# A decoder layer on eight cores: GpSimd's splits placed behind VectorE's subtractions, and six weight pieces moved

## Chip, cores and metric

The kernel runs on all 8 cores of one Trainium2 chip. Each core computes its own 4 of the 32 batch entries; nothing passes between cores. The metric is the device time of the slowest core in microseconds, as a median over runs.

## The reference

One decoder layer in float32 on `x` (32, 56, 128) with a context `ctx` (32, 1500, 96), each of its three parts followed by a residual and a layer normalization. Cut to what matters:

```python
x = layernorm(x + self_attention(x))          # 16 heads of 8, 4 groups of keys, causal
q = (x @ Wq); k = ctx @ Wk; v = ctx @ Wv      # 8 heads of 64, 1500 keys
p = softmax(q k^T * 64**-0.5)
x = layernorm(x + (p v) @ Wo + bo)
scores = softmax(x @ gate_w); top 2 of 8 experts
y = sum over experts of weight * (silu(x @ w_gate) * (x @ w_up)) @ w_down
x = layernorm(x + y + the same with a shared expert)
```

## The kernel before

A core has four batches of 56 queries; the batches are paired for the parts that take 112 rows at once. The prologue does the self-attention of the first pair, that of the second pair ends in the first batch. Then come the four batches of the cross-attention, each in twelve steps of 125 keys, and last the expert stage with 18 units.

Float32 products are made of parts: an operand is rounded to a `hi` part and the rest, `lo`, is subtracted out, and TensorE multiplies hi by hi, lo by hi and hi by lo. So at a step it runs three matmuls for the scores (lines 637 to 639 of the profile), and three for the sums with the values (652 to 654). ScalarE takes the exponential of two steps twice, once into `p_hi` and once into `p_whole` (816, 818), and VectorE subtracts one from the other into `p_lo` (932): 6 subtractions a batch, 24 in all, each of 125x896 elements with both inputs in SBUF. VectorE also takes 12 row maxima for the next batch out of PSUM (924).

The context and the weights are split between ScalarE and GpSimd. A piece is loaded by SP, ScalarE copies it into its `hi` part (720), GpSimd subtracts that from the raw piece into its `lo` part (1080 for the context in key layout, `ct_lo`, three pieces a batch; 1086 for the context in value layout, `v_lo`, three a batch; 1092 for the expert weights, nine pieces, `gu_lo` for pieces 0 to 5 and `wd_hl` for 6 to 8). A raw buffer is loaded again when GpSimd has left it: SP waits for the split. The weight pieces have two raw halves, so piece i is asked for when piece i - 2 is split.

The order of everything is one list that `schedule()` writes. Each engine walks it and does its own items, in order; semaphores do the rest. An item `("w", 5)` is a copy on ScalarE, a split on GpSimd and a load of piece 7 on SP. In the list (n, t) is step t of batch n, both counted from 0; the text speaks of the first to the fourth batch. `("lo", n, u)` is a `p_lo`. It stands one odd step behind the exponentials it needs.

GpSimd has other small work: the two operations of `rstd` for a normalization (1060, 1062), which wait for VectorE's `mv` and are waited for by `x_ln` (906), and `x_rows` behind it (1075). The second normalization of the first pair falls into the first steps of the fourth batch: `Y` (947), `stats2` (900, 902), `rstd`, `x2` (906), then the transpose `X2T` on TensorE (580), which starts the routing to the experts.

Of the kernel before, what the change touches and what calls it, by code (L numbers as in the profile page):

```python
# [17 lines left out]
B = B_ALL // CORES  # L18
# [42 lines left out]
def schedule():  # L61
# [29 lines left out]
    for k in range(2, MAXES):  # L91
# [12 lines left out]
    after = {(3, 0): [("Y", 0, 0)], (3, 1): [("Y", 0, 1)], (3, 2): [("Y", 0, 2), ("stats2", 0)], (3, 4): [("x2", 0)],  # L104
             (3, 5): [("X2T", 0)], (3, 7): [("logits", 0)], (3, 9): [("gate", 0, 0)], (3, 10): [("gate", 0, 1)],
             (3, 11): [("gate", 0, 2)]}
    weights = {(0, 0): 2, (0, 5): 3, (0, 9): 4, (1, 3): 5, (1, 8): 6, (2, 3): 7, (2, 7): 8}
    for n in range(B):
        for t in range(STEPS):
            add(("scores", n, t))  # L110
            if t == 4 and n:
                add(("save", n - 1))
            if t % 2:
                add(("exp", n, t // 2))
            add(*lane.get((n, t), ()))
            if (n, t) in weights:
                add(("w", weights[n, t]))
            if t % 2 and t >= 3:
                add(("lo", n, t // 2 - 1))
            elif n and t == 1:  # L120
                add(("lo", n - 1, USES - 1))
            add(*after.get((n, t), ()))
            if n + 1 < B:
                first, count = sum(paces[n][:t]), sum(paces[n][t:t + 1])
                add(*(("max", n + 1, k) for k in range(first, first + count)))

            if t == 5:
                add(("sums", n, 0))
            if t >= 5 or t < 4 and n:
                add(("sums", n, t - 4) if t >= 5 else ("sums", n - 1, NT - 4 + t))  # L130
            if t == 0 and 0 < n < B - 1:
                add(("ct", n + 1, 2))
            if (n, t) == (0, 2):
                add(("ct", 1, 2))
            if t in (6, 8) and n + 2 < B:
                add(("ct", n + 2, (6, 8).index(t)))
            if t == 11 and n + 1 < B:
                add(("v", n + 1, 0))
            if t in (1, 5) and n:
                add(("v", n, 1 + t // 5))  # L140


    def unit(m):
# [37 lines left out]
def bass_decoder_layer(nc, x_t, x_n, ctx_n, ctx_t, s_w, s_wp_t, s_bias, x_wqk, x_wvo, gate_w, w_all, consts, out):  # L181
    with ExitStack() as ctx:
# [860 lines left out]
        def _(pool):  # L1043
# [8 lines left out]
            for k, (ap, value) in enumerate(((bits(ct_hi[CX:CX + 1, 0, :]), 1.0), (bits(ct_hi[CX:CX + 1, 1, :]), 1.0),  # L1052
                                             (vo_prod[CX:CX + 1, :, 0:C], 0.0), (vo_prod[CX:CX + 1, :, C:C + 1], 1.0))):
                fill(ap, value).then_inc(rows_set, 1)
                pool.wait_ge(rows_set, k + 1)

            def inverse(k, p):

                pool.wait_ge(mv_set, k)
                ptt(rstd[p][:, 0:1], mv[p][:, 1:2], eps[:, :], ALU.add).then_inc(ve_set, 1)  # L1060
                pool.wait_ge(ve_set, k)
                ptt(rstd[p][:, 1:2], rstd[p][:, 0:1], nhalf[:, :], ALU.pow).then_inc(rstd_set, 1)
# [13 lines left out]

            def split_ct(item, n, c):
                s, cols = n % 2, slice(c * CHUNK, (c + 1) * CHUNK)
                pool.wait_ge(cthi_set, CHUNKS * n + c + 1)
                ptt(ct_lo[:, s, cols], ct_raw[0:CX, c, :], bits(ct_hi[0:CX, s, cols]), ALU.subtract)\  # L1080
                    .then_inc(ctlo_set, 1)

            def split_v(item, n, part):
                s, tiles = n % 2, slice(part * V_TILES, (part + 1) * V_TILES)
                pool.wait_ge(vhi_set, V_PARTS * n + part + 1)
                ptt(v_lo[0:KT, s, tiles, :], v_raw[:, tiles, :], bits(v_hi[0:KT, s, tiles, 0:CX]), ALU.subtract)\  # L1086
                    .then_inc(vlo_set, 1)
# [93 lines left out]
```

## Time and profile before

| | us |
|---|---|
| median of 3 runs | 156.93 (155.79 to 158.3) |
| profiled execution | 157.02 |
| span of its slowest core, core 7 | 155.2 (others 151.6 to 154.7) |
| TensorE busy in it | 137.7 |
| VectorE busy | 105.8 |
| ScalarE busy | 90.5 |
| GpSimd busy | 66.7 |

The rows below are all of core 7, in microseconds from the start of its span. The prologue lasts to about 41 us, the first batch to 58, the second to 77, the third to 97, the fourth to 119, and the expert stage to the end. PE is TensorE, DVE VectorE, ACT ScalarE, POOL GpSimd. In a timeline a row is one instruction, or several of one form in a row ("x3"), with its start and its length; an idle time of the engine ahead of it stands in brackets, with the engine and line that ended it. Matmul lengths overlap, so idle time, not busy time, tells where TensorE stood. An instruction that has begun and cannot go on is shown as a longer one, not as idle time.

### The profile page before, as it was taken

What the parts mean: (1) busy time and instruction counts of PE and PEld (TensorE: products, weight loads), DVE (VectorE), ACT (ScalarE), POOL (GpSimd) and SP (SyncE); (2) the same over time, 40 slices, a digit from 0 to 9 for tenths busy, and PEclk for the clock granted to TensorE, in tenths of its full rate; (3) what the DMA queues carried; (4) which work ended last, traced back from release to release, by engine and by line L of the source; (5) the groups of instructions that cost most, each with busy time, mean ns of one, the idle gap of its engine ahead of it and who ended that gap; (6) DMA issues with size and microseconds to landing.
All of it is one profiled execution on the core that took longest, in us unless ns stands there. A gap on an engine that the chain in (4) does not pass through costs nothing.

```text
span 155.2 us, 2209 instructions; the slowest of 8 cores (151.6 to 155.2 us)
## 1 busy us (share of the span) xinstructions
PE 137.7 (89%) x735; PEld 104.9 (68%) x735; DVE 105.8 (68%) x224; ACT 90.5 (58%) x161; POOL 66.7 (43%) x73
## 2 busy tenths in 40 slices
PE   6499998999797999988989999997999978999960
PEld 2365655763475878866868788886887857868840
DVE  0316516599379893699896989387658597698542
ACT  3041663487299459785969768867578523444420
POOL 8904407146879635837376493435440001401001
PEclk9999999999999999999999999999999999999997
DMA  4999832004565330413340002200000000000000
GB/s 82 203 241 197 193 144 72 0 0 104 152 175 176 106 87 12 108 43 99 105 151 0 0 0 65 87 0 0 0 0 0 4 0 2 0 2 4 15 0 15
DMA packets 4819, 10.26 MB, mean 66 GB/s; under 512 B 676, under 2 KB 2900, under 8 KB 4808
## 3 DMA queue, kind: packets, MB, share of 16 engines
q1 hardware_dynamic: 4520, 9.78, 24.3%
q10 hardware_dynamic: 288, 0.35, 1.1%
q8 instruction: 6, 0.10, 0.3%
q14 instruction: 5, 0.04, 0.1%
HBM read 10.01 MB, written 0.11 MB: 65 GB/s over the span
## 4 chain that ended last, share of the span: by engine, by line
PE 60%; DVE 23%; DMA 4%; issue 4%; POOL 3%; ACT 3%; POOLq 0%; ACTq 0%; DVEq 0%
DVE mx L924 6%; PE ps_a L616 6%; PE ps_u L652 5%; PE ps_u L654 5%; PE ps_u L653 5%; DVE p_lo L932 4%; DMA sw<-in_s_w 4%; PE ps_b L637 4%; PE ps_b L638 4%; PE ps_b L639 4%; DVE r_ln L947 3%; PE ps_b L695 2%; PE ps_a L670 2%; PE ps_a L672 2%; PE ps_a L671 2%
## 5 line engine op out<-in xcount | busy, mean ns | idle before, releaser
L924 DVE TENSOR_REDUCE mx<-ps_a 112x1 f32<-112x500 f32 x48 | 30.8, 670 | 8.4 <-PE ps_a L616 8.2
L932 DVE TENSOR_TENSOR p_lo<-p_whole,p_hi 125x896 fp32r<-125x896 f32 x24 | 31.0, 1295 | 5.2 <-ACT p_whole L818 5.2
L816 ACT ACTIVATE p_hi<-ps_b 125x896 fp32r<-125x896 f32 x24 | 22.1, 920 | 18.6 <-PE ps_b L639 18.4
L818 ACT ACTIVATE p_whole<-ps_b 125x896 f32<-125x896 f32 x24 | 21.9, 913 | 0.0
L1080 POOL TENSOR_TENSOR ct_lo<-ct_raw,ct_hi 96x500 fp32r<-96x500 f32 x12 | 15.8, 1322 | 9.6 <-ACT ct_hi L720 9.6
L616 PE MATMUL ps_a<-ct_hi,xq_hi 96*112 96x500 f32 x48 | 18.5, 413 | 1.6 <-DVE mx L924 1.4
L652 PE MATMUL ps_u<-p_hi,v_hi 125*97 125x448 f32 x48 | 18.3, 382 | 0.7 <-DVE p_lo L932 0.7
L1086 POOL TENSOR_TENSOR v_lo<-v_raw,v_hi 125x384 fp32r<-125x384 f32 x12 | 13.1, 1096 | 12.4 <-ACT v_hi L720 12.4
L637 PE MATMUL ps_b<-xq_hi,ct_hi 97*125 97x448 f32 x48 | 17.9, 373 | 0.0
L638 PE MATMUL ps_b<-xq_lo,ct_hi 96*125 96x448 f32 x48 | 17.7, 368 | 0.0
L654 PE MATMUL ps_u<-p_hi,v_lo 125*96 125x448 f32 x48 | 17.6, 366 | 0.0
L653 PE MATMUL ps_u<-p_lo,v_hi 125*97 125x448 f32 x48 | 17.5, 365 | 0.0
L639 PE MATMUL ps_b<-xq_hi,ct_lo 96*125 96x448 f32 x48 | 17.5, 365 | 0.0
L1060 POOL TENSOR_TENSOR rstd<-mv,eps 112x1 f32<-112x1 f32 x6 | 3.0, 497 | 32.2 <-DVE mv L902 32.2
L1092 POOL TENSOR_TENSOR gu_lo<-w_raw,gu_hi 128x768 fp32r<-128x768 f32 x6 | 11.2, 1863 | 12.9 <-ACT gu_hi L720 12.8
L831 ACT ACTIVATE p_s<-ps_a 112x256 f32<-112x256 f32 x18 | 6.9, 385 | 12.9 <-PE ps_a L672 12.8
L616 PEld LDWEIGHTS ps_a<-ct_hi,xq_hi 96*112 96x112 f32 x48 | 8.2, 174 | 6.7 <-issue 5.5
L1092 POOL TENSOR_TENSOR wd_hl<-w_raw,wd_hl 128x768 fp32r<-128x768 f32 x3 | 7.8, 2608 | 7.7 <-ACT wd_hl L720 7.7
L695 PE MATMUL ps_b<-wd_hl,v_hi 128*112 128x256 f32 x36 | 10.4, 341 | 0.4 <-DVE v_lo L1018 0.4
L637 PEld LDWEIGHTS ps_b<-xq_hi,ct_hi 97*125 97x125 f32 x48 | 8.9, 186 | 2.7 <-ACT xq_hi L720 0.5
L1013 DVE SCALAR_TENSOR_TENSOR ct_raw<-ps_a,wt,p_s 112x256 f32<-112x256 f32 x16 | 7.7, 482 | 4.2 <-ACT p_s L831 3.9
L638 PEld LDWEIGHTS ps_b<-xq_lo,ct_hi 96*125 96x125 f32 x48 | 9.0, 188 | 1.0
(216 smaller groups left out, 286.4 us busy)
## 6 DMA issues: line engine op xcount, KB each, us to landing
w_raw<-in_w_all SPq DMA_DIRECT2D x9, 384.0 KB, 4.0
ct_raw<-in_ctx_t SPq DMA_DIRECT2D x12, 187.5 KB, 6.1
v_raw<-in_ctx_n SPq DMA_DIRECT2D x4, 562.5 KB
p_whole<-in_x_wqk SPq DMA_DIRECT2D x1, 448.0 KB, 8.3
p_whole<-in_x_wvo SPq DMA_DIRECT2D x1, 448.0 KB, 9.7
sw<-in_s_w ACTq DMA_DIRECT2D x1, 256.0 KB, 6.6
cst<-in_consts SPq DMA_DIRECT2D x1, 180.0 KB, 6.8
xt<-in_x_t SPq DMA_DIRECT2D x1, 112.0 KB, 3.2
```

The source lines that it names most:

```text
L616: mm(ps_a[k % 2][0:PT, 0:CHUNK], xq_hi[0:CX, n, r * PT:(r + 1) * PT], ct_hi[0:CX, s, chunk * CHUNK:(chunk + 1) * CHUNK], start=True, stop= ...
L637: mm(dst, ct_hi[:, s, keys], xq_hi[:, n, :], start=True, stop=False)
L638: mm(dst, ct_hi[0:CX, s, keys], xq_lo[:, n, :], start=False, stop=False)
L639: ins = mm(dst, ct_lo[:, s, keys], xq_hi[0:CX, n, :], start=False, stop=True)
L652: mm(ps_u[0:CX + 1, 0:XR], v_hi[0:KT, s, t, :], hi, start=(t == 0), stop=False, skip_group_check=True)
L653: mm(ps_u[0:CX + 1, 0:XR], v_hi[0:KT, s, t, :], lo, start=False, stop=False, skip_group_check=True)
L654: ins = mm(ps_u[0:CX, 0:XR], v_lo[0:KT, s, t, :], hi, start=False, stop=(t == NT - 1), skip_group_check=True)
L816: act_f(p_hi[use % 3][0:KT, :, :], src, ACT.Exp, scale=X_SCALE)
L818: act_f(p_raw[use % 2][0:KT, :, :], src, ACT.Exp, scale=X_SCALE).then_inc(exp_raw, 1)
L924: reduce(mx[:, r, chunk:chunk + 1], ps_a[k % 2][0:PT, 0:CHUNK], AX.X, ALU.max).then_inc(a_max, 1)
L932: tt(p_lo[use % 3][0:KT, :, :], p_raw[use % 2][0:KT, :, :], bits(p_hi[use % 3][0:KT, :, :]), ALU.subtract).then_inc(plo_set, 1)
L1092: ptt(lo, w_source(i), bits(hi), ALU.subtract).then_inc(w_pool, 1)
```

## The change

The list's rule for the splits becomes a table, and `behind_lo` adds a wait. Each split that stands behind the first score step of the first batch now also waits on `plo_set` for the last `p_lo` that stands ahead of it in the list, up to the 19th; piece 6 is left out, and what stands behind the 20th or a later one waits for none. In the table nearly all splits stand at odd steps. Weight pieces 4 and 5 move from steps (0, 9) and (1, 3) to (2, 7) and (2, 9), and pieces 6, 7 and 8 from (1, 8), (2, 3) and (2, 7) to (3, 0), (3, 2) and (3, 6). The orders of TensorE and VectorE stay as they are; those of ScalarE, GpSimd and SP change.

```diff
--- before.py
+++ after.py
@@ -104,7 +104,11 @@
     after = {(3, 0): [("Y", 0, 0)], (3, 1): [("Y", 0, 1)], (3, 2): [("Y", 0, 2), ("stats2", 0)], (3, 4): [("x2", 0)],
              (3, 5): [("X2T", 0)], (3, 7): [("logits", 0)], (3, 9): [("gate", 0, 0)], (3, 10): [("gate", 0, 1)],
              (3, 11): [("gate", 0, 2)]}
-    weights = {(0, 0): 2, (0, 5): 3, (0, 9): 4, (1, 3): 5, (1, 8): 6, (2, 3): 7, (2, 7): 8}
+    weights = {(0, 0): 2, (3, 0): 6, (3, 2): 7, (3, 6): 8}
+    splits = {(0, 3): ("ct", 1, 2), (0, 5): ("w", 3), (0, 7): ("ct", 2, 0), (0, 9): ("ct", 2, 1), (0, 11): ("v", 1, 0),
+              (1, 1): ("v", 1, 1), (1, 3): ("ct", 2, 2), (1, 5): ("v", 1, 2), (1, 7): ("ct", 3, 0), (1, 9): ("ct", 3, 1),
+              (1, 11): ("v", 2, 0), (2, 1): ("v", 2, 1), (2, 3): ("ct", 3, 2), (2, 5): ("v", 2, 2), (2, 7): ("w", 4),
+              (2, 9): ("w", 5), (2, 11): ("v", 3, 0), (3, 1): ("v", 3, 1), (3, 5): ("v", 3, 2)}
     for n in range(B):
         for t in range(STEPS):
             add(("scores", n, t))
@@ -119,6 +123,8 @@
                 add(("lo", n, t // 2 - 1))
             elif n and t == 1:
                 add(("lo", n - 1, USES - 1))
+            if (n, t) in splits:
+                add(splits[n, t])
             add(*after.get((n, t), ()))
             if n + 1 < B:
                 first, count = sum(paces[n][:t]), sum(paces[n][t:t + 1])
@@ -128,16 +134,6 @@
                 add(("sums", n, 0))
             if t >= 5 or t < 4 and n:
                 add(("sums", n, t - 4) if t >= 5 else ("sums", n - 1, NT - 4 + t))
-            if t == 0 and 0 < n < B - 1:
-                add(("ct", n + 1, 2))
-            if (n, t) == (0, 2):
-                add(("ct", 1, 2))
-            if t in (6, 8) and n + 2 < B:
-                add(("ct", n + 2, (6, 8).index(t)))
-            if t == 11 and n + 1 < B:
-                add(("v", n + 1, 0))
-            if t in (1, 5) and n:
-                add(("v", n, 1 + t // 5))
 
 
     def unit(m):
@@ -1054,6 +1050,13 @@
                 fill(ap, value).then_inc(rows_set, 1)
                 pool.wait_ge(rows_set, k + 1)
 
+            def behind_lo(item):
+
+                place = SCHEDULE.index(item)
+                lows = sum(s[0] == "lo" for s in SCHEDULE[:place])
+                if place > PROLOGUE and lows <= USES * (B - 1) + 1 and item[:2] != ("w", 6):
+                    wait(pool, plo_set, lows)
+
             def inverse(k, p):
 
                 pool.wait_ge(mv_set, k)
@@ -1076,18 +1079,21 @@
 
             def split_ct(item, n, c):
                 s, cols = n % 2, slice(c * CHUNK, (c + 1) * CHUNK)
+                behind_lo(item)
                 pool.wait_ge(cthi_set, CHUNKS * n + c + 1)
                 ptt(ct_lo[:, s, cols], ct_raw[0:CX, c, :], bits(ct_hi[0:CX, s, cols]), ALU.subtract)\
                     .then_inc(ctlo_set, 1)
 
             def split_v(item, n, part):
                 s, tiles = n % 2, slice(part * V_TILES, (part + 1) * V_TILES)
+                behind_lo(item)
                 pool.wait_ge(vhi_set, V_PARTS * n + part + 1)
                 ptt(v_lo[0:KT, s, tiles, :], v_raw[:, tiles, :], bits(v_hi[0:KT, s, tiles, 0:CX]), ALU.subtract)\
                     .then_inc(vlo_set, 1)
 
             def split_w(item, i):
                 hi, lo = w_parts(i)
+                behind_lo(item)
                 pool.wait_ge(w_hi_set, i + 1)
                 ptt(lo, w_source(i), bits(hi), ALU.subtract).then_inc(w_pool, 1)
                 if i == 0:
```

GpSimd in the second batch, before: from the first of its three value splits to the second context split for the fourth batch.

```order
L1086 TENSOR_TENSOR v_lo<-v_raw,v_hi 125x384 [waits vhi_set]
L1080 TENSOR_TENSOR ct_lo<-ct_raw,ct_hi 96x500 [waits cthi_set]
L1086 TENSOR_TENSOR v_lo<-v_raw,v_hi 125x384 [waits vhi_set]
L1092 TENSOR_TENSOR gu_lo<-w_raw,gu_hi 128x768 [waits w_hi_set]
L1086 TENSOR_TENSOR v_lo<-v_raw,v_hi 125x384 [waits vhi_set]
L1080 TENSOR_TENSOR ct_lo<-ct_raw,ct_hi 96x500 [waits cthi_set]
L1092 TENSOR_TENSOR wd_hl<-w_raw,wd_hl 128x6x128 [waits w_hi_set]
L1080 TENSOR_TENSOR ct_lo<-ct_raw,ct_hi 96x500 [waits cthi_set]
```

And after, from the same value split to the first two of the third batch; the waits on `plo_set` are new.

```order
L1091 TENSOR_TENSOR v_lo<-v_raw,v_hi 125x384 [waits vhi_set,plo_set] x2
L1084 TENSOR_TENSOR ct_lo<-ct_raw,ct_hi 96x500 [waits cthi_set,plo_set]
L1091 TENSOR_TENSOR v_lo<-v_raw,v_hi 125x384 [waits vhi_set,plo_set]
L1084 TENSOR_TENSOR ct_lo<-ct_raw,ct_hi 96x500 [waits cthi_set,plo_set] x2
L1091 TENSOR_TENSOR v_lo<-v_raw,v_hi 125x384 [waits vhi_set,plo_set] x2
```

The two weight pieces, 5 and 6, have left this stretch, and the context split that stood between the first two value splits has moved behind the second.

GpSimd at the end of the third and in the fourth batch, before (`rstd0` is the second normalization of the first pair, `g8` belongs to the routing):

```order
L1086 TENSOR_TENSOR v_lo<-v_raw,v_hi 125x384 [waits vhi_set]
L1092 TENSOR_TENSOR wd_hl<-w_raw,wd_hl 128x6x128 [waits w_hi_set]
L1086 TENSOR_TENSOR v_lo<-v_raw,v_hi 125x384 [waits vhi_set] x2
L1060 TENSOR_TENSOR rstd0<-mv0,eps 112x1 [waits mv_set]
L1062 TENSOR_TENSOR rstd0<-rstd0,nhalf 112x1 [waits ve_set]
L1086 TENSOR_TENSOR v_lo<-v_raw,v_hi 125x384 [waits vhi_set]
L1100 TENSOR_TENSOR g8<-euler,g8 112x8 [waits lane_free0]
```

And after:

```order
L1098 TENSOR_TENSOR gu_lo<-w_raw,gu_hi 128x768 [waits w_hi_set,plo_set] x2
L1091 TENSOR_TENSOR v_lo<-v_raw,v_hi 125x384 [waits vhi_set,plo_set]
L1098 TENSOR_TENSOR wd_hl<-w_raw,wd_hl 128x6x128 [waits w_hi_set]
L1091 TENSOR_TENSOR v_lo<-v_raw,v_hi 125x384 [waits vhi_set,plo_set]
L1098 TENSOR_TENSOR wd_hl<-w_raw,wd_hl 128x6x128 [waits w_hi_set,plo_set]
L1063 TENSOR_TENSOR rstd0<-mv0,eps 112x1 [waits mv_set]
L1065 TENSOR_TENSOR rstd0<-rstd0,nhalf 112x1 [waits ve_set]
L1091 TENSOR_TENSOR v_lo<-v_raw,v_hi 125x384 [waits vhi_set]
L1098 TENSOR_TENSOR wd_hl<-w_raw,wd_hl 128x6x128 [waits w_hi_set]
L1106 TENSOR_TENSOR g8<-euler,g8 112x8 [waits lane_free0]
```

Five weight pieces, 4 to 8, now stand in this stretch, where before there was one; piece 7 stands directly ahead of `rstd0`.

ScalarE at the same place, before, from its copy of piece 8 on (the `xq_hi` of one row takes the row maxima of the next batch):

```order
L720 ACTIVATE wd_hl<-w_raw 128x6x128 [waits w_ld0]
L816 ACTIVATE p_hi1<-ps_b0 125x896 [waits pv_done,b_full]
L818 ACTIVATE p_whole<-ps_b0 125x896 [waits plo_set]
L720 ACTIVATE xq_hi<-side 1x448 [waits lane_full0]
L816 ACTIVATE p_hi2<-ps_b1 125x896 [waits pv_done,b_full]
L818 ACTIVATE p_whole<-ps_b1 125x896 [waits plo_set]
L720 ACTIVATE v_hi<-v_raw 125x4x96 [waits pv_done,v_ld]
L816 ACTIVATE p_hi0<-ps_b0 125x896 [waits pv_done,b_full]
L818 ACTIVATE p_whole<-ps_b0 125x896 [waits plo_set]
L720 ACTIVATE v_hi<-v_raw 125x4x96
L816 ACTIVATE p_hi1<-ps_b1 125x896 [waits pv_done,b_full]
```

And after, from its copy of piece 5 on:

```order
L716 ACTIVATE gu_hi<-w_raw 128x768 [waits w_ld1]
L716 ACTIVATE xq_hi<-side 1x448 [waits lane_full0]
L812 ACTIVATE p_hi2<-ps_b1 125x896 [waits pv_done,b_full]
L814 ACTIVATE p_whole<-ps_b1 125x896 [waits plo_set]
L716 ACTIVATE v_hi<-v_raw 125x4x96 [waits pv_done,v_ld]
L716 ACTIVATE wd_hl<-w_raw 128x6x128 [waits w_ld0]
L812 ACTIVATE p_hi0<-ps_b0 125x896 [waits pv_done,b_full]
L814 ACTIVATE p_whole<-ps_b0 125x896 [waits plo_set]
L716 ACTIVATE v_hi<-v_raw 125x4x96
L716 ACTIVATE wd_hl<-w_raw 128x6x128 [waits w_ld1]
L812 ACTIVATE p_hi1<-ps_b1 125x896 [waits pv_done,b_full]
L814 ACTIVATE p_whole<-ps_b1 125x896 [waits plo_set]
```

Pieces 5, 6 and 7 stand between the exponentials, piece 5 ahead of the `xq_hi` row, pieces 6 and 7 each behind a value copy.

## Rows read from the trace of the kernel before

**Rows 1.** TensorE timeline, 66 to 112 us: rows behind an idle time, and line 637 once.

```profile
68.19 0.45 PE L616 MATMUL ps_a<-ct_hi,xq_hi 96*112 96x500 f32 x1 [0.42 <-DVE mx L924]
...
72.19 0.45 PE L616 MATMUL ps_a<-ct_hi,xq_hi 96*112 96x500 f32 x1 [0.66 <-DVE mx L924]
...
79.30 0.44 PE L652 MATMUL ps_u<-p_hi,v_hi 125*97 125x448 f32 x1 [0.74 <-DVE p_lo L932]
...
88.53 0.45 PE L616 MATMUL ps_a<-ct_hi,xq_hi 96*112 96x500 f32 x1 [0.28 <-DVE mx L924]
...
99.52 0.37 PE L637 MATMUL ps_b<-xq_hi,ct_hi 97*125 97x448 f32 x1
...
108.51 0.29 PE L580 MATMUL side<-cst,x_ln 112*128 112x112 f32 x1 [0.89 <-DVE x_ln L906]
```

**Rows 2.** VectorE timeline, second and third batch.

```profile
67.38 1.98 DVE L924 TENSOR_REDUCE mx<-ps_a 112x1 f32<-112x500 f32 x3
...
69.27 2.18 DVE L932 TENSOR_TENSOR p_lo<-p_whole,p_hi 125x896 fp32r<-125x896 f32 x1
...
76.97 4.34 DVE L932 TENSOR_TENSOR p_lo<-p_whole,p_hi 125x896 fp32r<-125x896 f32 x2
...
86.35 1.45 DVE L932 TENSOR_TENSOR p_lo<-p_whole,p_hi 125x896 fp32r<-125x896 f32 x1
...
89.62 1.08 DVE L932 TENSOR_TENSOR p_lo<-p_whole,p_hi 125x896 fp32r<-125x896 f32 x1
```

**Rows 3.** GpSimd timeline, second and third batch.

```profile
68.66 1.85 POOL L1092 TENSOR_TENSOR gu_lo<-w_raw,gu_hi 128x768 fp32r<-128x768 f32 x1 [2.52 <-ACT gu_hi L720]
...
76.45 1.85 POOL L1092 TENSOR_TENSOR wd_hl<-w_raw,wd_hl 128x768 fp32r<-128x768 f32 x1 [2.79 <-ACT wd_hl L720]
...
78.26 2.09 POOL L1080 TENSOR_TENSOR ct_lo<-ct_raw,ct_hi 96x500 fp32r<-96x500 f32 x1
...
84.70 1.25 POOL L1080 TENSOR_TENSOR ct_lo<-ct_raw,ct_hi 96x500 fp32r<-96x500 f32 x1
...
85.91 0.93 POOL L1086 TENSOR_TENSOR v_lo<-v_raw,v_hi 125x384 fp32r<-125x384 f32 x1
...
89.15 3.26 POOL L1092 TENSOR_TENSOR wd_hl<-w_raw,wd_hl 128x768 fp32r<-128x768 f32 x1 [2.30 <-ACT wd_hl L720]
...
95.94 2.72 POOL L1092 TENSOR_TENSOR wd_hl<-w_raw,wd_hl 128x768 fp32r<-128x768 f32 x1 [2.65 <-ACT wd_hl L720]
```

**Rows 4.** ScalarE timeline, end of the third batch and start of the fourth.

```profile
95.02 0.85 ACT L720 ACTIVATE wd_hl<-w_raw 128x768 fp32r<-128x768 f32 x1
...
98.06 0.54 ACT L720 ACTIVATE xq_hi<-side 1x448 fp32r<-1x448 f32 x1
...
102.24 0.92 ACT L816 ACTIVATE p_hi<-ps_b 125x896 fp32r<-125x896 f32 x1 [0.99 <-PE ps_b L639]
...
103.85 0.52 ACT L720 ACTIVATE v_hi<-v_raw 125x384 fp32r<-125x384 f32 x1
```

**Rows 5.** VectorE timeline, end of the third batch and start of the fourth.

```profile
98.07 1.54 DVE L932 TENSOR_TENSOR p_lo<-p_whole,p_hi 125x896 fp32r<-125x896 f32 x1 [1.11 <-ACT p_whole L818]
...
102.39 1.09 DVE L932 TENSOR_TENSOR p_lo<-p_whole,p_hi 125x896 fp32r<-125x896 f32 x1
...
106.19 1.06 DVE L932 TENSOR_TENSOR p_lo<-p_whole,p_hi 125x896 fp32r<-125x896 f32 x1
...
107.96 0.41 DVE L906 TENSOR_SCALAR x_ln<-ps_a,mv,rstd 112x128 f32<-112x128 f32 x1 [0.72 <-POOL rstd L1062]
```

**Rows 6.** GpSimd timeline, fourth batch and one row of the expert stage.

```profile
104.45 0.94 POOL L1086 TENSOR_TENSOR v_lo<-v_raw,v_hi 125x384 fp32r<-125x384 f32 x1 [2.19 <-ACT v_hi L720]
...
106.35 0.94 POOL L1060 TENSOR_TENSOR rstd<-mv,eps 112x1 f32<-112x1 f32 x1 [0.95 <-DVE mv L902]
...
128.09 0.19 POOL L1060 TENSOR_TENSOR rstd<-mv,eps 112x1 f32<-112x1 f32 x1 [13.80 <-DVE mv L902]
```

**Rows 7.** The tile `w_raw`: loads, from issue to landing.

```profile
DMA to landing us min/median/max: 3.2/4.0/15.1
```

## The prediction

> **What bounds the kernel now.** I read the TensorE timeline first, for the places where it stands still, then what VectorE and GpSimd do just ahead of each place. From 48 us to the end of the fourth batch TensorE issues matmuls back to back and stands five times, 0.42 + 0.66 + 0.74 + 0.28 + 0.89 = 2.99 us in all [rows 1]. Nothing that this change touches can win more than that; the expert stage that follows holds none of these splits.
>
> Three of the five places have one cause. A `p_lo` subtraction takes 1.08 us alone (at 89.62), and 2.18, 4.34 for two and 1.45 where a split of GpSimd had begun before it [rows 2, 3]. At 69.27 the split of a weight piece had run since 68.66; the subtraction is 1.10 us too long, the maximum behind it comes late, and TensorE stands 0.66. The pair at 76.97 is 2.18 too long (splits at 76.45 and 78.26): 0.74. The one at 86.35 is 0.37 too long (split at 85.91): 0.28. The three maxima at 67.38 beside the same weight split keep 0.66 each (1.98 for three): only the subtraction and the splits shut each other out. The 0.42 at 68.19 falls ahead of the stretched subtraction of 69.27, so it stays. The 0.89 at 108.51 is another chain: VectorE's statistics, GpSimd's two small operations for `rstd`, `x_ln`, then the transpose `X2T` [rows 1, 5, 6].
>
> **The change, part by part.**
>
> *Splits behind a subtraction.* Each split of batches one to three now names the last `p_lo` written ahead of it, and nearly all stand at odd steps, with ScalarE's copy behind that step's two exponentials. The wait itself will seldom decide, because ScalarE's copy ends after the named subtraction; what moves the splits is the later copy and the weight pieces that leave. Followed through the second batch: the weight split of 68.66 gives way to a context split, 1.25 us alone (at 84.70) [rows 3]. Begun at 68.66 at the latest it is over by 69.9, the subtraction ends by about 70.9 instead of 71.45, and most of the 0.66 closes. Of the pair at 76.97 the first meets the end of a context split (0.3 us), and the second begins before the split that now waits for the first: the 0.74 closes. At 85.91 the context split that ran just ahead has left for a later step, so the value split comes sooner against the subtraction: most of the 0.28 closes. The sum is at most 0.66 + 0.74 + 0.28 = 1.68 us. A new meeting is possible in the third batch (the last context split against the subtraction of 89.62). I take 1.6; the bounds are 0 (meetings only change places) and 1.68. Queued behind the waiting splits stand other splits and, in the first batch, `x_rows` of pair 1, which is read only behind the fourth batch. SP's context and value loads wait for these splits, but the copies of what they bring stand at least six steps later. In the first batch TensorE does not stand after 48 us, so its moved pieces are worth nothing either way.
>
> *Pieces 4 and 5 in the third batch.* Piece 4 takes the place that piece 8 has at 95.94, and like it lets the subtraction first and takes 2.72 us, to 98.66 [rows 3]. Piece 5's copy (0.85) now stands ahead of the `xq_hi` copy of 98.06, which then ends at 99.45 instead of 98.60 [rows 4]; the matmul that needs it starts at 99.52 [rows 1]. I cost that at nothing; without this cover it costs up to 0.85.
>
> *Pieces 6, 7 and 8 in the fourth batch.* GpSimd's queue is in order, and piece 7 stands ahead of `rstd` of the second normalization. Today `rstd` begins at 106.35 on a GpSimd that had been idle for 0.95, and `x_ln` and `X2T` follow directly: VectorE waited 0.72 and TensorE 0.89 for it [rows 1, 5, 6]. Splits and subtractions take turns, so the queue from 98.66 on is a sum: the subtraction begun at 98.07 gets its turn, 1.0; piece 5, 1.85; a value split, 0.94; the subtraction of 102.39, 1.08; piece 6, 1.85; a value split, 0.94; piece 7, 1.85; the subtraction of 106.19, 1.08. Together 10.6, so GpSimd is free for `rstd` at 109.25; its first operation takes 0.19 alone (at 128.09) and is through at 109.45, where today it is through at 106.35 + 0.94 = 107.29. That is 2.2 later. A handover from a subtraction to a split gives 0.14 back (89.62 + 1.08 + 1.85 = 92.55, and the split of 89.15 ends at 92.41); three of them make 0.4, which leaves 1.8. Lower bound 0.7: the subtraction of 102.39 finds a gap between two splits and falls out of the sum. Upper bound 2.2: no handover gives anything back. TensorE has nothing to do there, its wait of 0.89 becomes 2.7, and no later place returns it, for the exponentials and subtractions behind it wait for TensorE. ScalarE's three copies of 0.85 fall into idle times such as the 0.99 ahead of 102.24 [rows 4]: nothing, or up to 0.85 if that cover is gone. Piece 8 runs behind `rstd`, and is needed only when the expert stage begins: nothing. SP's loads of pieces 6, 7 and 8 move behind all context and value loads; what they can cost is rival B.
>
> The Trainium skill weighs on one term here. In the trace the weight split of 89.15 had begun 0.47 us ahead of the subtraction of 89.62, and yet it was the split that stood, 3.26 us instead of 1.85, while the subtraction took 1.08 [rows 2, 3]. The page "SBUF — State Buffer" (Who interferes with whom) says that when a VectorE instruction with two SBUF inputs meets a GpSimd instruction that reads SBUF, the one that issues first holds the shared port for its whole length. By that, piece 7 could hold off the subtraction of 106.19, `rstd` would follow 0.2 sooner and the sum below would be 157.0; the row decides, and I keep 1.8.
>
> *Sum.* The profiled execution took 157.02 us (span 155.2 on its slowest core, 1.8 around it), 0.1 over the median of the three runs shown. 157.02 - 1.6 + 1.8 = 157.2.
>
> **The rivals.** *A, the transpose is hardly later.* If no more than the lower bound of 0.7 remains, the gains stand: 157.02 - 1.68 + 0.7 = 156.0, and 155.3 with no cost at all. For it: GpSimd's idle 0.95 ahead of 106.35 is free room. Against: piece 7's copy cannot end before 103.85 + 0.52 + 0.85 = 105.2 [rows 4], and 1.85 from there is 107.1.
>
> *B, slower: the load of piece 7.* SP asks for piece 6 when piece 4 has left its half of `w_raw`, and for piece 7 when piece 5 has, at about 98.66 + 1.0 + 1.85 = 101.5. A weight load takes 4.0 us in the median, 3.2 at the least and 15.1 at the most [rows 7], so it lands at 105.5, while ScalarE stands at its copy from 104.4. That is still in time for piece 7's turn at about 106.3. Each microsecond past 4 from issue to landing delays the copy, and soon `rstd`, by one: with 7 us the landing is 108.5, the copy ends at 109.35, the split at 111.2, `x_ln` comes at about 112.0 instead of 107.96, and the time is 157.02 - 1.6 + 4.0 = 159.4. Against it: the value load ahead of it in the queue is asked for more than a third of a batch earlier.
>
> The skill's page "DMA: Bandwidth & Descriptors" (Anatomy of one DMA) gives a fixed 2.0 us and 436 GB/s for the rest, for loads that GpSimd issues; an estimate from it for 384 KB is 2.9 us, and by it rival B could hardly occur. The rows have 4.0 for loads of this very size, so B keeps its chance.
>
> *C, the gains do not come:* a wait that is already met orders nothing, and the splits meet other subtractions instead. Then some 0.3 is left of the gain, and 157.02 - 0.3 + 1.8 = 158.5. For it: ScalarE's copies, not the waits, set most starts.
>
> **How the numbers follow.** The forecast of 157.2 has a chance of 0.52, A 0.22, B 0.10, C 0.16. The range from 155.3 (A without cost) to 158.9 (C with the upper bound of the cost) leaves out B and little else. A difference under 2%, 3.1 us, can hardly be told from no change in this kernel, whose three runs spread over 2.5 us. Faster than 153.8 would need more than all 2.99 us of rows 1: 0.04. Slower than 160.1 needs B with a landing near 8 us: 0.06. The rest is 0.90.
>
> **What would show it.** In the changed kernel's trace: nearly all `p_lo` rows of the second and third batch at 1.08 to 1.4, and TensorE without its 0.66 and 0.74 there, so that the fourth batch begins about 1.6 us sooner; then a wait of some 2.7 us ahead of the `X2T` transpose, with `rstd` on GpSimd directly behind piece 7. I am wrong if that wait stays near 0.9 (A), if ScalarE stands longer than 1.5 us for a weight load in the fourth batch (B), or if subtractions of 2 us remain in the second and third (C).

## The result, and the profile after

The changed kernel takes 159.12 us in the median (157.25 to 159.99, 21 runs), the kernel before 157.31 us on the same chip: a ratio of 1.0093, 95% interval 1.0066 to 1.012, or about 1.5 us more. The ratio is estimated from the fast runs alone, 16 of the changed kernel's 21, and is not the quotient of the two medians, which lie 1.8 apart. The forecast was 0.2 more. The profiled execution took 157.57 us, with a span of 155.8 on core 0, whose rows follow. Line numbers up to that of `x_ln` are lower by 4 than before: the scores are 633 to 635, the sums 648 to 650, `p_lo` 928, `mx` 920, `X2T` 576, `x_ln` 902; on GpSimd `rstd` is 1063 and 1065, `ct_lo` 1084, `v_lo` 1091, the weight splits 1098.

TensorE's timeline after, the rows that answer to [rows 1], with the first expert matmul:

```profile
66.09 0.45 PE L612 MATMUL ps_a<-ct_hi,xq_hi 96*112 96x500 f32 x1 [0.43 <-DVE mx L920]
...
95.73 0.37 PE L633 MATMUL ps_b<-xq_hi,ct_hi 97*125 97x448 f32 x1
...
106.36 0.42 PE L576 MATMUL side<-cst,x_ln 112*128 112x112 f32 x1 [2.52 <-DVE x_ln L902]
...
108.82 0.57 PE L633 MATMUL ps_b<-xq_hi,ct_hi 97*125 97x448 f32 x1
...
119.42 0.40 PE L666 MATMUL ps_a<-gu_hi,x2t_hi 128*112 128x512 f32 x1
```

The stands of 0.66 and 0.74 are gone, that of 0.28 has shrunk below what the timeline shows; the 0.43 is left, and the 0.89 ahead of `X2T` has become 2.52. From the fourth batch's first score matmul to `X2T` it was 108.51 - 99.52 = 8.99 [rows 1], and is 106.36 - 95.73 = 10.63. Less plain to see is that a score matmul behind it shows 0.57 instead of 0.37, and that the first expert matmul comes 119.42 - 106.36 = 13.06 behind `X2T`. In the profile of before it came 10.42 behind.

VectorE's timeline after, to be read against [rows 2, 5]:

```profile
67.17 1.43 DVE L928 TENSOR_TENSOR p_lo<-p_whole,p_hi 125x896 fp32r<-125x896 f32 x1
...
70.63 1.08 DVE L928 TENSOR_TENSOR p_lo<-p_whole,p_hi 125x896 fp32r<-125x896 f32 x1
...
74.11 1.51 DVE L928 TENSOR_TENSOR p_lo<-p_whole,p_hi 125x896 fp32r<-125x896 f32 x1
75.94 1.09 DVE L928 TENSOR_TENSOR p_lo<-p_whole,p_hi 125x896 fp32r<-125x896 f32 x1 [0.32 <-ACT p_whole L814]
...
85.85 1.08 DVE L928 TENSOR_TENSOR p_lo<-p_whole,p_hi 125x896 fp32r<-125x896 f32 x1
...
102.44 2.65 DVE L928 TENSOR_TENSOR p_lo<-p_whole,p_hi 125x896 fp32r<-125x896 f32 x1
105.80 0.41 DVE L902 TENSOR_SCALAR x_ln<-ps_a,mv,rstd 112x128 f32<-112x128 f32 x1 [0.72 <-POOL rstd L1065]
```

No subtraction of the second and third batch is longer than 1.54 us, where there were 2.18 and 4.34 for two. The long one now stands in the fourth batch, at 102.44.

GpSimd's timeline after, from the last context split to `rstd`, against [rows 3, 6]:

```profile
85.36 2.68 POOL L1084 TENSOR_TENSOR ct_lo<-ct_raw,ct_hi 96x500 fp32r<-96x500 f32 x1 [2.29 <-ACT ct_hi L716]
...
92.21 2.65 POOL L1098 TENSOR_TENSOR gu_lo<-w_raw,gu_hi 128x768 fp32r<-128x768 f32 x1 [3.13 <-ACT gu_hi L716]
95.12 2.39 POOL L1098 TENSOR_TENSOR gu_lo<-w_raw,gu_hi 128x768 fp32r<-128x768 f32 x1 [0.26 <-ACT gu_hi L716]
...
98.94 2.50 POOL L1098 TENSOR_TENSOR wd_hl<-w_raw,wd_hl 128x768 fp32r<-128x768 f32 x1 [0.15 <-ACT wd_hl L716]
101.40 0.94 POOL L1091 TENSOR_TENSOR v_lo<-v_raw,v_hi 125x384 fp32r<-125x384 f32 x1
102.30 1.84 POOL L1098 TENSOR_TENSOR wd_hl<-w_raw,wd_hl 128x768 fp32r<-128x768 f32 x1
104.10 1.04 POOL L1063 TENSOR_TENSOR rstd<-mv,eps 112x1 f32<-112x1 f32 x1
105.21 0.56 POOL L1065 TENSOR_TENSOR rstd<-rstd,nhalf 112x1 f32<-112x1 f32 x1
```

This is the chain that the prediction summed: pieces 5 and 6, two value splits, piece 7, the subtraction's turn, `rstd`. From 92.21 on GpSimd is idle for 0.75 us in all, and `rstd` begins behind piece 7. It then stands, taking 1.04 instead of the 0.19 that it takes alone [rows 6], until the subtraction of 102.44 ends at 105.09.

ScalarE's timeline after, the `xq_hi` copy and the copies of pieces 5 and 6:

```profile
94.13 0.84 ACT L716 ACTIVATE gu_hi<-w_raw 128x768 fp32r<-128x768 f32 x1
95.00 0.54 ACT L716 ACTIVATE xq_hi<-side 1x448 fp32r<-1x448 f32 x1
...
98.02 0.84 ACT L716 ACTIVATE wd_hl<-w_raw 128x768 fp32r<-128x768 f32 x1 [0.31 <-DMA w_raw<-in_w_all]
```

`xq_hi` ends at 95.54, and the matmul that takes it starts at 95.73 without a stand. The only wait for a weight load here is 0.31.

The table of busy time by stretch, core 0 of after (columns: length, busy time of PE, PEld, DVE, ACT and POOL, then TensorE's granted clock, DMA share, GB/s):

```profile
93.70:103.80 10.10, 10.10 (x60) 8.65 (x58) 7.69 (x18) 9.34 (x14) 9.36 (x6) 1.00 0.46 140
103.80:106.40 2.60, 0.07 (x2) 0.07 (x1) 1.88 (x3) 2.47 (x4) 1.89 (x3) 0.82 0.04 15
106.40:108.00 1.60, 1.60 (x5) 1.30 (x6) 1.60 (x3) 1.04 (x3) 1.48 (x2) 0.50 0.00 0
...
110.00:112.00 2.00, 2.00 (x7) 1.68 (x6) 0.00 (x0) 0.00 (x0) 0.63 (x1) 0.50 0.00 0
112.00:114.00 2.00, 2.00 (x13) 1.72 (x12) 0.39 (x2) 1.59 (x2) 0.87 (x1) 0.93 0.00 0
```

The granted clock is 1.00, the 2.4 GHz level, up to the stand; during the stand it falls to 0.50, the 1.2 GHz level, stays there some 6 us while matmuls run, and returns. In 110 to 112 seven matmuls run where 112 to 114 has thirteen. The same table on core 7 of after, whose wait ahead of `X2T` was 2.53, shows no fall:

```profile
105.00:107.30 2.30, 0.00 (x0) 0.00 (x1) 1.58 (x3) 2.17 (x4) 1.66 (x3) 1.00 0.00 1
107.30:109.00 1.70, 1.67 (x9) 1.46 (x10) 1.70 (x3) 1.12 (x3) 1.51 (x2) 1.00 0.00 0
```

It fell on cores 0 to 4, not on 5 to 7. On cores 1, 3 and 4 it fell 0.3 to 0.5 us behind the end of the stand, and fewer matmuls ran at the lower level: on core 1, where `X2T` starts at 104.78, the granted clock is 0.50 from 105.2 to 108.4 and 1.00 from 108.6 on. The Trainium skill, page "TensorE: Matmul & The Clock Gate" (Part 1: The HAM clock gate), says that the array's clock passes a gate with two settings, half and full, set by how busy TensorE has been; the 0.50 and 1.00 agree.

The prologue lasts 37 to 43 us, differently on every core and in every execution of every kernel, so the stages are compared from the first score matmul on. The medians over the 8 cores, each stage from the first score matmul of a batch to that of the next, to `X2T`, and from `X2T` to the first expert matmul (smallest and largest core in brackets), in us:

| kernel | 1st | 2nd | 3rd | 4th to `X2T` | `X2T` to experts | experts |
|---|---|---|---|---|---|---|
| before | 18.66 | 21.04 | 18.31 | 8.99 | 10.45 [10.41, 10.47] | 36.31 |
| after | 18.81 | 19.52 | 18.12 | 10.63 | 11.98 [10.45, 13.14] | 36.34 |
| difference | +0.15 | -1.52 | -0.19 | +1.64 | +1.53 | +0.03 |

The sum, +1.6, lies between the +1.5 of the ratio and the +1.8 of the medians.

### The profile page after: what moved, and what is told of

Its sections match the earlier page's. It is cut to its first block, busy times and chain, and to the rows that moved or that the text cites. A ratio compares the mean times of both kernels' runs of the same rounds, so it can differ in the third digit from the quotient of the medians.

```text
span 155.8 us, 2228 instructions; the slowest of 8 cores (151.2 to 155.8 us)
## 1 busy us (share of the span) xinstructions
PE 139.4 (90%) x735; PEld 106.5 (68%) x735; DVE 104.5 (67%) x224; ACT 90.7 (58%) x161; POOL 68.3 (44%) x73
## 4 chain that ended last, share of the span: by engine, by line
PE 60%; DVE 15%; POOL 8%; DMA 5%; ACT 5%; issue 4%; POOLq 0%; ACTq 0%; DVEq 0%
PE ps_a L612 6%; PE ps_u L648 5%; PE ps_u L650 5%; PE ps_u L649 5%; PE ps_b L633 4%; PE ps_b L634 4%; PE ps_b L635 4%; DVE mx L920 4%; DMA sw<-in_s_w 3%; POOL gu_lo L1098 3%; POOL wd_hl L1098 2%; PE ps_b L691 2%; PE ps_a L666 2%; DMA w_raw<-in_w_all 2%; PE ps_a L668 2%
## 5 line engine op out<-in xcount | busy, mean ns | idle before, releaser
L928 DVE TENSOR_TENSOR p_lo<-p_whole,p_hi 125x896 fp32r<-125x896 f32 x24 | 29.9, 1247 | 5.4 <-ACT p_whole L814 5.4
L1084 POOL TENSOR_TENSOR ct_lo<-ct_raw,ct_hi 96x500 fp32r<-96x500 f32 x12 | 17.1, 1427 | 21.1 <-ACT ct_hi L716 21.0
L648 PE MATMUL ps_u<-p_hi,v_hi 125*97 125x448 f32 x48 | 18.9, 395 | 0.1
L650 PE MATMUL ps_u<-p_hi,v_lo 125*96 125x448 f32 x48 | 18.2, 379 | 0.0
L649 PE MATMUL ps_u<-p_lo,v_hi 125*97 125x448 f32 x48 | 18.2, 379 | 0.0
L635 PE MATMUL ps_b<-xq_hi,ct_lo 96*125 96x448 f32 x48 | 18.0, 374 | 0.0
L1098 POOL TENSOR_TENSOR gu_lo<-w_raw,gu_hi 128x768 fp32r<-128x768 f32 x6 | 12.4, 2061 | 10.8 <-ACT gu_hi L716 10.8
L691 PE MATMUL ps_b<-wd_hl,v_hi 128*112 128x256 f32 x36 | 10.4, 341 | 0.4 <-DVE v_lo L1014 0.4
L635 PEld LDWEIGHTS ps_b<-xq_hi,ct_lo 96*125 96x125 f32 x48 | 9.3, 194 | 0.9
```

Source lines behind the costliest of these rows:

```text
L635: ins = mm(dst, ct_lo[:, s, keys], xq_hi[0:CX, n, :], start=False, stop=True)
L648: mm(ps_u[0:CX + 1, 0:XR], v_hi[0:KT, s, t, :], hi, start=(t == 0), stop=False, skip_group_check=True)
L649: mm(ps_u[0:CX + 1, 0:XR], v_hi[0:KT, s, t, :], lo, start=False, stop=False, skip_group_check=True)
L650: ins = mm(ps_u[0:CX, 0:XR], v_lo[0:KT, s, t, :], hi, start=False, stop=(t == NT - 1), skip_group_check=True)
L928: tt(p_lo[use % 3][0:KT, :, :], p_raw[use % 2][0:KT, :, :], bits(p_hi[use % 3][0:KT, :, :]), ALU.subtract).then_inc(plo_set, 1)
```

## The experiments

The theory after the two traces: (a) the gain is that GpSimd's weight splits leave the second batch, and the waits on `plo_set` do nothing; (b) a weight split ahead of `rstd` costs the longer wait; (c) that wait costs as much again because TensorE's clock falls in it. The rivals: the waits or the new table bring the gain; the time behind `X2T` is lost to ScalarE's and GpSimd's later weight pieces, which crowd that stretch. Each number behind "Measured" is the ratio to the kernel before on the same chip, with its 95% interval; stages are medians over the cores.

### Pieces 7 and 8 two steps later

```diff
-    weights = {(0, 0): 2, (3, 0): 6, (3, 2): 7, (3, 6): 8}
+    weights = {(0, 0): 2, (3, 0): 6, (3, 4): 7, (3, 8): 8}
```

> The changed kernel with pieces 7 and 8 two steps later, at (3, 4) and (3, 8), so that piece 7 stands behind rstd on GpSimd. Theory (the gain of 1.6 us in the second and third batch is real; the wait of 2.5 us ahead of X2T and the fall of the clock behind it take it back): the wait is 0.9 again, the granted clock stays at 1.00 through the fourth batch on all cores, and the time is about 1.6 us under the kernel before, ratio 0.990. Rival (the waits on plo_set or the later copies cost time somewhere else): the ratio stays at 1.00 or above.

Measured: 0.9966 [0.9939, 0.9993]. The wait ahead of `X2T` is 0.93 to 1.09 again, the fourth batch reaches it in 9.04, and the clock stays at 1.00 there on all cores. But `X2T` to the experts is 11.44, not 10.45. TensorE's waits in this kernel, 104 to 118 us:

```profile
PE ps_u L648 <- DVE p_lo L928: 1.1, 1, 1.1
PE side L576 <- DVE x_ln L902: 0.9, 1, 0.9
```

VectorE's `x2t_lo` behind `X2T`:

```profile
108.54 0.28 DVE L960 TENSOR_TENSOR x2t_lo<-side,x2t_hi 128x112 fp32r<-128x112 f32 x1 [1.51 <-ACT x2t_hi L716]
```

A new wait of 1.1 has come behind `X2T`: ScalarE copies piece 7 ahead of its copy of the transposed rows, VectorE stands 1.51 for that copy, and the next subtraction is late. So (b) and the return of the clock are borne out; the ratio of 0.990 was missed, by a wait that nobody had forecast.

### Matmuls without use ahead of the transpose

```diff
-              (3, 5): [("X2T", 0)], (3, 7): [("logits", 0)], ...
+              (3, 5): [("busy", 11), ("X2T", 0)], (3, 7): [("logits", 0)], ...
```

> The changed kernel with 11 matmuls on TensorE directly ahead of X2T, into a bank that nobody reads there; 11 x 0.205 = 2.3 us, which is what TensorE stands for now. Theory (the clock falls because TensorE stands): X2T is no earlier, the granted clock stays at 1.00 behind it on all cores, X2T to the first expert matmul takes 10.5 us on all cores instead of 10.5 to 13.1, and the time is that of the kernel before within 0.3 us plus 0.1 forecast without a clock, ratio 1.000 to 1.003. Rival (the fall has another cause, such as the work that follows): ratio 1.009 as for the changed kernel.

Measured: 0.9974 [0.9945, 1.0003], a little under the 1.000 to 1.003 expected. The eleven matmuls (112x112 by 448 columns, into a bank that nobody reads) fill all but 0.43 to 1.14 of the wait; `X2T` comes at 10.63 into the fourth batch as in after (11.29 on one core), no sooner. The granted clock around it, core 1:

```profile
104.00:106.00 2.00, 2.00 (x12) 1.68 (x11) 1.93 (x4) 2.00 (x4) 2.00 (x2) 1.00 0.52 146
106.00:108.00 2.00, 2.00 (x12) 1.24 (x10) 1.35 (x1) 1.86 (x4) 1.92 (x3) 1.00 0.13 51
108.00:110.00 2.00, 1.56 (x8) 1.20 (x8) 1.93 (x4) 1.72 (x4) 1.24 (x2) 1.00 0.00 0
110.00:112.00 2.00, 2.00 (x13) 1.75 (x12) 1.23 (x1) 0.00 (x0) 2.00 (x2) 1.00 0.00 0
```

It stays at 1.00, and `X2T` to the experts is 10.43 to 10.47 on all eight cores, before's value, with all of after's weight pieces in place. That decides (c): the 1.53 behind `X2T` are the clock, and not crowding by the pieces.

### Without the waits

```diff
-                if place > PROLOGUE and lows <= USES * (B - 1) + 1 and item[:2] != ("w", 6):
-                    wait(pool, plo_set, lows)
+                return
```

> The changed kernel without any of the added waits on plo_set; the order of items stays. Theory (the waits are met by the time ScalarE's copy is done): splits, TensorE and time are those of the changed kernel, ratio 1.009. Rival (the waits are what keeps splits and subtractions apart): p_lo rows of 1.8 us and more come back in the second and third batch, TensorE stands 0.7 there again, ratio 1.013 or more. Second rival (the waits themselves hold GpSimd up): ratio 1.005 or less.

Measured: 1.0084 [1.005, 1.0118]; the batches take 18.73, 19.40 and 18.08, no longer than with the waits. The wait ahead of `X2T` was 2.46 to 2.66, and the clock fell on all eight cores. The waits bring nothing.

### The pieces alone

Before's rule for the context and value splits, with the pieces moved alone:

```diff
-    weights = {(0, 0): 2, (0, 5): 3, (0, 9): 4, (1, 3): 5, (1, 8): 6, (2, 3): 7, (2, 7): 8}
+    weights = {(0, 0): 2, (0, 5): 3, (2, 7): 4, (2, 9): 5, (3, 0): 6, (3, 4): 7, (3, 8): 8}
```

> The kernel before with its own rule for context and value splits and no new waits, and only the weight pieces moved: 4 and 5 to (2, 7) and (2, 9), 6 to (3, 0), 7 and 8 to (3, 4) and (3, 8). If the gain comes from weight pieces that leave the second and third batch, TensorE's waits of 0.66 and 0.74 are gone or halved and the ratio is 0.990 to 0.995. If it comes from the moved context and value splits, those waits stay and the ratio is 1.00.

Measured: 0.9971 [0.9939, 1.0004], short of the 0.990 to 0.995 expected, as `X2T` to the experts takes 11.29 with piece 7 at this place, nearly as in the first experiment. TensorE's stands in its second and third batch:

```profile
66.62 0.45 PE L616 MATMUL ps_a<-ct_hi,xq_hi 96*112 96x500 f32 x1 [0.42 <-DVE mx L924]
...
85.23 0.45 PE L616 MATMUL ps_a<-ct_hi,xq_hi 96*112 96x500 f32 x1 [0.28 <-DVE mx L924]
```

The 0.66 and 0.74 are gone without any of the table, and the second batch takes 19.34, less than after's 19.52. The 0.28 stays: that one is all but closed by the table, which gives some 0.15 in the third batch and takes as much in the first and in the second.

### Pieces 7 and 8 last, with before's rule and with the table

```diff
-    weights = {(0, 0): 2, (0, 5): 3, (0, 9): 4, (1, 3): 5, (1, 8): 6, (2, 3): 7, (2, 7): 8}
+    weights = {(0, 0): 2, (0, 5): 3, (2, 7): 4, (2, 9): 5, (3, 0): 6, (3, 6): 7, (3, 9): 8}
```

> The kernel before with its own rule and no new waits; pieces 4 and 5 at (2, 7) and (2, 9), 6 at (3, 0), 7 at (3, 6) and 8 at (3, 9), so that ScalarE's copies of 7 and 8 stand behind its x2t_hi copy. Theory (with pieces 7 and 8 at (3, 4) and (3, 8) the copy of piece 7 held x2t_hi up, and with it x2t_lo and the next p_lo, for 0.8 us): that wait is gone, X2T to the first expert matmul takes 10.5 us again, ratio 0.990. Rival (a late weight split always meets a p_lo on which TensorE waits): a wait on p_lo of 0.7 us or more stays, ratio 0.995 or more.

Measured: 0.9905 [0.9868, 0.9942]. The 1.1 of the first experiment is gone; `X2T` to the experts is 11.05. What is left stands on TensorE's weight loads, core 2:

```profile
117.18 0.17 PEld L670 LDWEIGHTS ps_a<-gu_hi,x2t_hi 128*112 128x112 f32 x1 [0.64 <-POOL wd_hl L1092]
```

The first expert matmul now waits for GpSimd's split of piece 8, 0.64. The expert stage is 0.5 longer, 36.79; which wait in it makes that, no run separates. By the stages this kernel is 0.65 faster than the one before, by the ratio, from seven runs, 1.5; what makes up the difference no run shows.

The same two moves in after, with its table and its waits:

```diff
-    weights = {(0, 0): 2, (3, 0): 6, (3, 2): 7, (3, 6): 8}
+    weights = {(0, 0): 2, (3, 0): 6, (3, 6): 7, (3, 9): 8}
```

> The changed kernel with its table and its waits, pieces 7 and 8 at (3, 6) and (3, 9). If the table of context and value splits and the waits are worth nothing beside the moved weight pieces, the time is that of the kernel with the old rule and the same places of the pieces, within 0.3%. If they are worth something, it is faster by 0.3% or more.

Measured: 0.9952 [0.9924, 0.998], and the stages of the kernel just told, but for +0.15, +0.19 and -0.14 in the three batches. The ratio is 0.0047 higher, outside the 0.3% named for "worth nothing", though the two intervals overlap. Table and waits together bring nothing: they cost 0.2 us by the stages, and 0.7 by the ratios.

### Piece 2 two steps later as well

The kernel with before's rule and pieces 7 and 8 last, and piece 2 moved besides:

```diff
-    weights = {(0, 0): 2, ...
+    weights = {(0, 2): 2, ...
```

> The run with pieces 7 and 8 at (3, 6) and (3, 9), and besides piece 2 at (0, 2) instead of (0, 0), behind rstd of the second pair's first normalization, which waits for piece 2 in the first batch just as it waited for piece 7 in the fourth. Theory: TensorE's wait of 0.93 us ahead of line 541 goes to 0.3 or less, ratio 0.985. Rival (the piece then holds up the first exponentials or a p_lo instead): another wait of that size comes up in the first batch, ratio 0.990.

Measured: 0.9984 [0.9957, 1.0011], a miss: the wait ahead of line 541, `X1T` of the first batch, is 1.07 instead of 0.93, and that batch is 0.57 longer, 1.5 longer on cores 2 and 6. On these two the clock fell about 1 us behind that wait (0.50 from 46.1 to 49.3 on core 2). GpSimd and VectorE there, core 7:

```profile
43.78 1.53 POOL L1060 TENSOR_TENSOR rstd<-mv,eps 112x1 f32<-112x1 f32 x1 [2.86 <-DVE mv L902]
```

```profile
44.18 1.08 DVE L932 TENSOR_TENSOR p_lo<-p_whole,p_hi 125x896 fp32r<-125x896 f32 x1
```

With no split ahead of it `rstd` begins at once, and yet stands until the subtraction ends at 45.26. Piece 2 was not what held it.

### One piece ahead of rstd, in the kernel before

```diff
-    weights = {..., (1, 8): 6, (2, 3): 7, (2, 7): 8}
+    weights = {..., (1, 8): 6, (2, 3): 7, (3, 2): 8}
```

> The kernel before with piece 8 alone moved, from (2, 7) to (3, 2), directly ahead of rstd. Theory (a weight split ahead of rstd makes the wait, whatever else is changed): the wait ahead of X2T goes from 0.9 to 1.8 to 2.5 us; if the clock falls behind it on some cores the ratio is 1.010 to 1.02, if it stays 1.006. Rival (the wait of 2.5 us needs the whole queue of five pieces): it stays under 1.3 us and the ratio is 1.00.

Measured: 1.0076 [1.0041, 1.011]. TensorE and GpSimd, core 1:

```profile
109.24 0.42 PE L580 MATMUL side<-cst,x_ln 112*128 112x112 f32 x1 [1.80 <-DVE x_ln L906]
```

```profile
105.17 1.85 POOL L1092 TENSOR_TENSOR wd_hl<-w_raw,wd_hl 128x768 fp32r<-128x768 f32 x1
106.98 1.04 POOL L1060 TENSOR_TENSOR rstd<-mv,eps 112x1 f32<-112x1 f32 x1
```

One weight split ahead of `rstd` is enough: the wait is 1.80 on all cores, and the clock falls on five of eight, at the end of the wait on core 1 and 1.2 to 1.5 us behind it on four; there the experts come 11.9 to 12.0 behind `X2T`, on the other three 10.4. This is (b) and (c) without any other part of the change. The ratio lies between the 1.006 expected with the clock kept and the 1.010 with its fall on some cores.

### A second batch free of pieces

```diff
-    weights = {(0, 0): 2, (0, 5): 3, (0, 9): 4, (1, 3): 5, (1, 8): 6, (2, 3): 7, (2, 7): 8}
+    weights = {(0, 0): 2, (0, 5): 3, (0, 9): 4, (2, 3): 5, (2, 7): 6, (2, 9): 7, (3, 6): 8}
```

> Before's own rule for the context and value splits, with the weight pieces alone moved: pieces 2, 3, 4 in the first batch as before, 5, 6, 7 in the third, 8 at step (3, 6), none in the second batch and none ahead of rstd in the fourth. Theory (the gain is the two pieces that leave the second batch, the loss is the split ahead of rstd with the clock's fall behind it): second batch 19.3 us, the wait ahead of X2T 0.9, X2T to the first expert matmul 10.45 on all cores, 1.7 us less than before, ratio 0.989. Rival (three pieces in the third batch stretch subtractions there as two did in the second): third batch 0.5 or more longer, ratio 0.993 or above.

Measured: 0.9919 [0.9878, 0.9959], 155.25 us. The batches take 18.68, 19.34 and 18.31, the fourth reaches `X2T` in 9.09 with waits of 0.88 to 1.35 on seven cores, and the experts come 10.68 later. The third batch does not pay for its three pieces, so the rival falls. Faster than both kernels, with the gain of the change and without its loss. One core, 7, missed:

```profile
105.56 0.29 PE L580 MATMUL side<-cst,x_ln 112*128 112x112 f32 x1 [1.50 <-DVE x_ln L906]
```

```profile
107.00:109.00 2.00, 2.00 (x7) 1.67 (x6) 0.59 (x1) 0.32 (x1) 2.00 (x2) 0.50 0.00 0
```

A value split met a subtraction there (1.70), the wait was 1.50, and the clock fell 0.5 us behind it: 11.97 to the experts instead of 10.4 to 10.7.

### The first normalization of the second pair a step earlier

In the kernel just told:

```diff
-    ... (0, 2): [("S6", 1), ("stats1", 1)], (0, 4): [("x1", 1)],
+    ... (0, 2): [("S6", 1), ("stats1", 1)], (0, 3): [("x1", 1)],
```

> The same, and on VectorE the first normalization x1 of the second pair one step earlier, at (0, 3), ahead of the first subtraction, so that no subtraction can hold rstd of that normalization. Theory (a subtraction that starts later still holds a GpSimd operation that has begun): the wait ahead of line 541 falls from 0.93 to 0.3 or less, the first batch is 0.6 shorter, ratio 0.984. Rival (VectorE is late with the first subtraction, and TensorE stands for that instead): the first batch stays at 18.7, ratio 0.989.

Measured: 1.0083 [1.005, 1.0115], a miss on the other side of both theories. GpSimd and TensorE in the first batch, and the clock behind, core 3:

```profile
44.20 0.19 POOL L1060 TENSOR_TENSOR rstd<-mv,eps 112x1 f32<-112x1 f32 x1
```

```profile
47.93 1.03 PE L616 MATMUL ps_a<-ct_hi,xq_hi 96*112 96x500 f32 x2 [2.02 <-DVE mx L924]
```

```profile
50.00:52.00 2.00, 2.00 (x7) 1.70 (x6) 0.54 (x1) 0.00 (x0) 2.00 (x2) 0.50 0.00 0
```

With no subtraction beside it `rstd` takes 0.19 and the wait ahead of line 541 is gone, as the theory had it. But the first subtraction, now behind the normalization, starts 45.39 - 42.18 = 3.21 behind the first maximum, where it was 46.11 - 43.94 = 2.17 in the kernel just told (core 1); it meets a context split, takes 1.80, and TensorE stands 2.02 for the maximum behind it. All eight cores have this stand, and on five of them the clock falls 0.3 to 1.5 us behind its end: the first batch takes 19.9 on three cores and 21.3 to 21.5 on five.

### A second batch free of pieces, and three matmuls without use

```diff
-              (3, 5): [("X2T", 0)], (3, 7): [("logits", 0)], ...
+              (3, 5): [("busy", 3), ("X2T", 0)], (3, 7): [("logits", 0)], ...
```

> The kernel with the second batch free of weight pieces, and on TensorE three matmuls without use, some 0.6 us, ahead of the transpose X2T, into a bank that nobody reads. It adds work and leaves none out. Theory (a wait of 1.5 us ahead of X2T, which single cores have there, lowers TensorE's clock): the transpose comes no later, the idle time ahead of it falls to 0.3 on most cores and stays under 1 on all, X2T to the first expert matmul is at most 10.7 on every core, and the time is that of the same kernel without them or 0.3 to 0.5 us less, ratio 0.989. Rival (the added matmuls are pure load): the transpose comes 0.2 or more later on all cores, ratio 0.993 or above.

Measured: 0.9918 [0.988, 0.9956]. `X2T` comes no later (8.99), the waits ahead of it are 0.30 to 0.69, and no core is above 10.69 from there to the experts. The time is that of the kernel without them: on seven cores there was nothing to hold up.

## Why the prediction came out as it did

The forecast was 157.02 - 1.6 + 1.8 = 157.2 us. By the stages it should have been 157.02 - 1.56 + 1.64 + 1.53 = 158.6. The ratio puts the profiled execution at 157.02 x 1.0093 = 158.5, inside the range of 155.3 to 158.9, and the median of 159.12 lies 0.2 above it. That the change is within 2% held; that it is nearly nothing did not. The range reached 158.5 only because it was drawn wide enough for rival C.

*The three stands* were read rightly: long subtractions beside splits, worth 1.68, taken at 1.6, measured at 1.52 + 0.19 - 0.15 = 1.56. That the waits would seldom decide is shown by the kernel without them. What moves the splits was named as the later copies and the pieces that leave; it is the pieces that leave. They alone close the 0.66 and the 0.74, and the table's later copies only the 0.28, which they pay for elsewhere. Alone they shorten the second batch by 21.04 - 19.34 = 1.70, more than the 0.66 + 0.74 = 1.40 of idle time that the sum counted, so its bound of 1.68 was a little low. The new meeting came where it was named: the last context split begins at 85.36, and the subtraction of 85.85, 9.88 ahead of the fourth batch, is that of 89.62 in before (9.90 ahead). The split stood (2.68), the subtraction did not (1.08), and it cost nothing.

*Pieces 4 and 5* cost nothing, as costed: piece 4 takes 2.65 (2.72 forecast), and `xq_hi` is in time by 0.2.

*Piece 7 ahead of `rstd`* is the step that failed, in one of its two halves. The sum of the queue came out well: `x_ln` comes 105.80 - 95.73 = 10.07 into the fourth batch instead of 107.96 - 99.52 = 8.44, which is 1.63 later against 1.8, and TensorE's wait is 2.52 against 2.7. That is partly luck: the queue had 0.75 us of idle time that the sum did not count, and pieces 5 and 6 stood only 0.54 and 0.65 for subtractions that the sum took at 1.0 and 1.08. What failed is "TensorE has nothing to do there, its wait of 0.89 becomes 2.7, and no later place returns it": that took the cost to end with the wait. It does not. On five of eight cores TensorE's clock falls in the wait or within 0.5 us of its end, and matmuls run at the 1.2 GHz level for some 3 us on three cores and some 6 us on two: +1.53 in the median core, 0 on three, about 1.55 on three, about 2.65 on two. So the term of 1.8 is 1.64 + 1.53 = 3.2. The matmuls without use take the second part away and leave the first; the single piece moved in the kernel before brings both.

*The page on SBUF.* The rows of this change stand on both sides. Piece 7 begins at 102.30, 0.14 ahead of the subtraction of 102.44, and runs at once (1.84), while the subtraction stands (2.65). The rule of the page "SBUF — State Buffer" (Who interferes with whom) of the Trainium skill agrees with that. The context split of 85.36 begins 0.49 ahead of its subtraction and stands all the same, as the split of 89.15 did before [rows 3]. The 0.2 that hung on it decided nothing: `rstd` did not follow piece 7 at once, but stood until the subtraction was over.

*The rivals.* A would have needed `rstd` on time. B fell: ScalarE stood 0.31 for a weight load, and the loads of `w_raw` on this core landed after 3.0 us at the least, 3.3 in the median and 14.8 at the most, against 4.0 in the median before [rows 7]. The estimate of 2.9 from the page "DMA: Bandwidth & Descriptors" (Anatomy of one DMA) of the Trainium skill, for loads that GpSimd issues, lies nearer to these 3.3. C names the time that came, 158.5, but by another cause, which is luck: its gains did come, and the loss was larger than it said.

## What to carry to other kernels

A move of work off a bottleneck engine's path is worth what stands still there, and the rows of idle time give that well; but a stand that a move makes anew, on TensorE, is to be priced with the clock behind it: here as much again as the stand itself. Ahead of moving a long operation in front of a small one in an in-order queue, ask who waits for the small one. And when a change has three parts, try each part alone: here one part (two pieces out of the second batch) gave all, one took it back, and one did nothing.

## What the runs showed of the hardware

TensorE's clock fell in or shortly behind stands of 2.46 to 2.66 us (on all eight cores without the waits, on five of eight in after), of 2.02 and of 1.80 (five of eight each), on one core at one of 1.50, and on two of eight at one of 1.07, ahead of line 541 with piece 2 moved. Where it fell behind a stand, it did so up to 1.5 us after matmuls had begun again. It fell on no core at the stands of 0.88 to 1.36 ahead of `X2T`, nor at the 0.92 to 0.95 ahead of line 541 in the other kernels, and single cores kept it through 1.52 (core 7 of the last kernel but one) and 2.78 us (core 6 of after). At stands of the same length one core lost the clock and another did not; nothing here tells in advance which.

A GpSimd operation that begins shortly ahead of a subtraction is not sure to go first. Those that began 0.40 (`rstd` at 43.78), 0.47 [rows 2, 3] and 0.49 ahead (the split of 85.36) stood until the subtraction was over; piece 7, which followed directly on another split, went first with 0.14. Over the traces of all 13 kernels, the lead that sufficed for a split that began after an idle time differed by its form: value splits went first with 0.18 us and more (one with 0.03 stood), weight splits stood with 0.32 to 0.48 and went first from 0.51, context splits stood with 0.48 to 0.55 and went first from 0.68. Why it differs, no run here settles.
